# Extra TensorE passes round two edge loops, and the split and the clearing moved into the node update of a two-layer graph network

### Which function is being tuned?

```python
h = relu(layernorm(x))
m = relu(concat(h[src], edge_attr_16) @ w1a + b1a) @ w1b + b1b
agg = segment_sum(m, dst) / maximum(count(dst), 1)
x = x + relu(concat(h, agg) @ w2a + b2a) @ w2b + b2b

h = relu(layernorm(x))
m = relu(h[src] + edge_attr_32)
x = x + (1 + eps) * h + segment_sum(m, dst)
```

### What does the change do?

- In the last iteration of each edge loop, every chunk that has no later pick to sum gets 14 passes (`stream_passes`) whose result nobody reads, and 10 more stand ahead of the last scatter.
- In the update each batch but the last three gets one float32 product of 384 columns into a free bank. In the finish two passes stand between one step of the turns and the next.
- The split of `hidden` for layer 1 moves from the start of layer 1 into the update: VectorE masks, ScalarE copies the high part, GpSimd subtracts for the low part.
- The clearing of `sums` for layer 1, one memset on GpSimd after the last mean, becomes a strided ScalarE copy in each batch. Part of the clearing for layer 0 moves from ScalarE to VectorE.
- The first owner rows of layer 1 are loaded in the update. Two blocks end without a drain of GpSimd.

The diff, cut to its core:

```diff
@@
     OUT_BANKS = 7
+    FREE_BANK = 7
+    DRAIN_PASSES, WARM_BLOCKS, OUT_PASSES = 10, 8, 2
     LATE_ENDS = (20, 40, 60, 80, 92, 100)
     PLACES = ITERS * PICK_ROWS
+    SUM_COLS = N + 2 * WINDOW
     WIDES = 3
@@
                     act.wait_ge(places_ready, 1)
-                    for first, end in ((0, SCRATCH_EDGES), (SCRATCH_ROWS, SCRATCH)):
-                        nc.scalar.copy(sums[:, first:end], zero_col[:, 0:1].broadcast_to([P, end - first]))
+                    nc.scalar.copy(sums[:, 0:SCRATCH_EDGES], zero_col[:, 0:1].broadcast_to([P, SCRATCH_EDGES]))
                     act.wait_ge(edge_weights_in, 16 * N_EDGE_WEIGHTS)
@@
                     dve.wait_ge(places_ready, 1)
+                    dve.wait_ge(codes_turned, 2)
+                    nc.vector.memset(sums[:, SCRATCH_ROWS:SCRATCH], 0.0)
@@
+            idle_pick = NPICKS - 2 if layer == 0 else 0
             picks_ahead = [sum(pick.slot < k - 1 for pick in picks) - (k == 0) if layer == 0
@@
-            with nc.Block() as block:
+            with nc.Block(no_gpsimd_drain=True) as block:
                 @block.sync
@@
                         sp.wait_ge(owners_out, ROWS_MOVED)
-                    for b in range(len(batches)):
-                        load_owners(layer, b, 0)
+                        for b in range(len(batches)):
+                            load_owners(layer, b, 0)
                     for k in range(1, SLOTS):
@@
                                     sum_pieces(n, later)
+                            else:
+                                pe.wait_ge(pieces_placed, NPICKS * i + (NPICKS + idle_pick + 1))
+                                stream_passes(pick_home[idle_pick], len(products_of_a_pick))
                             if layer == 0 and not (last and k + 1 >= SLOTS):
@@
                                          start=True, stop=True).then_inc(w_mean_made, 1)
-                    else:
-                        pe.wait_ge(parts_split["split"], LN_STEPS)
-                        pe.wait_ge(parts_split["high_copied"], LN_STEPS)
                     for k in range(LOOK):
@@
                     chunks(ITERS - 1, last=True)
+                    stream_passes(pick_home[idle_pick], DRAIN_PASSES)
                     scatter(SLOTS - 1, ITERS - 1)
@@
                             last.then_inc(turned, 1)
+                            if q + 1 < OUT_BATCHES:
+                                stream_passes(FREE_BANK, OUT_PASSES)
@@
                         make_hots(0, 0)
-                        for step in range(LN_STEPS):
-                            keep_high(act, masked, step, parts_split)
                         make_hots(1, 0)
@@
                     else:
-                        for step in range(LN_STEPS):
-                            mask_high(dve, masked, step, None, parts_split)
-                            keep_low(nc.vector, dve, masked, step, parts_split)
-
@@
+        def stream_passes(home, passes):
+            for _ in range(passes):
+                nc.tensor.matmul(bank[home][:, 0:PIECE * D],
+                                 part_high[0:NP, 0:GROUP, :].rearrange("p b f -> p (b f)"),
+                                 part_high[0:NP, 0:PIECE, :].rearrange("p b f -> p (b f)"), start=True, stop=True)
@@
             hidden_out = sem("hidden_out")
-            cleared = sem("cleared")
             LATE_STEPS = len(LATE_ENDS)
+            parts = split_semaphores(1)
+            masked = [sb(f"masked_late{s}", [P, LN_BLOCKS, D], scope=scope) for s in range(2)]
+            SPLIT_AFTER = 4
+            split_last = [step for step in range(LATE_STEPS) if last_batch[step] + SPLIT_AFTER >= BATCHES]
+            def masked_late(step):
+                b = late_blocks(step)
+                return masked[step % 2][0:NP, 0:b.stop - b.start, :]
@@
                             mean(q + AHEAD)
+                            nc.tensor.matmul(bank[FREE_BANK][0:NP, 0:WARM_BLOCKS * H2], ident[0:NP, 0:NP],
+                                             self_part[0:NP, 0:WARM_BLOCKS, :].rearrange("p b n -> p (b n)"),
+                                             start=True, stop=True)
@@
+                    def clear_sums(q):
+                        act.wait_ge(means, q + 1)
+                        nc.scalar.copy(sums[0:D, 0:N].rearrange("f (p b) -> f p b", b=BLOCKS)[:, :, blocks(q)],
+                                       spread(zero_col[0:D, 0:1].broadcast_to([D, NP]), BATCH, 2))
+                    def keep_late_high(step):
+                        act.wait_ge(parts["masked"], step + 1)
+                        nc.scalar.copy(part_high[0:NP, late_blocks(step), :], masked_late(step)
+                                       ).then_inc(parts["high_copied"], 1)
+                    nc.scalar.copy(sums[0:D, N:SUM_COLS], zero_col[0:D, 0:1].broadcast_to([D, SUM_COLS - N]))
                     rectify(0)
@@
                                        ).then_inc(turned_copied, 1)
+                        clear_sums(q)
                                 root(act, step, norm, late_blocks)
+                            if q == last_batch[step] + SPLIT_AFTER:
+                                keep_late_high(step)
                     square(act, squares, LATE_STEPS - 1, norm, late_blocks)
                     root(act, LATE_STEPS - 1, norm, late_blocks)
+                    for step in split_last:
+                        keep_late_high(step)
@@
+                    def mask_late_high(step):
+                        dve.wait_ge(normed, step + 1)
+                        if step >= 2:
+                            dve.wait_ge(parts["split"], step - 1)
+                            dve.wait_ge(parts["high_copied"], step - 1)
+                        nc.vector.tensor_scalar(masked_late(step).bitcast(I32),
+                                                hidden[0:NP, late_blocks(step), :].bitcast(I32),
+                                                HIGH_BITS, HIGH_BITS, ALU.arith_shift_right,
+                                                ALU.logical_shift_left).then_inc(parts["masked"], 1)
@@
                                 centre(dve, step, norm, late_blocks)
+                            if q == last_batch[step] + SPLIT_AFTER:
+                                mask_late_high(step)
                     scale(dve, LATE_STEPS - 2, norm, late_blocks)
                     scale(dve, LATE_STEPS - 1, norm, late_blocks)
+                    for step in split_last:
+                        mask_late_high(step)
                     load_first_indices(sp, 1)
+                    for b in range(len(BATCHES_OF_PICKS[1])):
+                        load_owners(1, b, 0)
                     for step in range(LATE_STEPS):
@@
-                    pool.wait_ge(means, BATCHES)
-                    nc.gpsimd.memset(sums[0:D, :], 0.0).then_inc(cleared, 1)
-                    pool.wait_ge(cleared, 1)
+                    for step in range(LATE_STEPS):
+                        pool.wait_ge(parts["masked"], step + 1)
+                        b = late_blocks(step)
+                        nc.gpsimd.tensor_tensor(part_low[0:NP, b, :], hidden[0:NP, b, :], masked_late(step),
+                                                ALU.subtract).then_inc(parts["split"], 1)
+                    pool.wait_ge(parts["split"], LATE_STEPS)
```

More of the change, by code:

```diff
@@ L119, in gnn_kernel @@
         stats = sb("stats", [P, 4, BLOCKS])
-        sums = sb("sums", [P, N + 2 * WINDOW])
+        sums = sb("sums", [P, SUM_COLS])
         w_msg = sb("w_msg", [P, GROUP, H1])
@@ L208, in gnn_kernel @@
         SCRATCH = SCRATCH_ROWS + 5 * PLACES
-        assert SCRATCH <= N + 2 * WINDOW
+        assert SCRATCH <= SUM_COLS
         sources = sums[:, 0:SCRATCH_EDGES].bitcast(I32).rearrange("p (i k t) -> p i k t", k=SLOTS, t=TILES)
@@ L505, in _ @@
                     pool.wait_ge(tail_fills, 1)
-                    nc.gpsimd.memset(sums[:, SCRATCH:N + 2 * WINDOW], 0.0).then_inc(tail_fills, 1)
+                    nc.gpsimd.memset(sums[:, SCRATCH:SUM_COLS], 0.0).then_inc(tail_fills, 1)
                     for k in range(SLOTS):
@@ L682, in sum_near_windows @@
             owner_hot = sb(f"owner_hot{layer}", [P, PIECES * NPICKS * P], F32R, scope=scope)
-            masked = sb("masked1", [P, LN_BLOCKS, D], scope=scope) if layer else None
-            parts_split = split_semaphores(1) if layer else None
             places_flat = places[:, :, :].rearrange("p i r -> p (i r)")
```

### Where does the old version spend its time?

The page is one execution under the profiler, slowest core; times in us unless marked ns, Lnnn a source line. Parts: engine busy times, 40 slices in busy tenths (PEclk is TensorE's granted clock), DMA queues, the critical chain, the costliest instruction groups (busy, mean ns, idle before and its releaser), DMA issues. The chain is left out here.

```text
span 6311.4 us, 136774 instructions
## 1 busy us (share of the span) xinstructions
PE 6015.8 (95%) x34208; PEld 4698.4 (74%) x34209; DVE 3829.5 (61%) x6765; ACT 4048.1 (64%) x8654; POOL 4646.0 (74%) x4907
## 2 busy tenths in 40 slices
PE   7999999999999999999979999999999999999999
PEld 5777777777777777777767777777777777777777
DVE  6665555555555555555556666666666666666665
ACT  5776666666666666666636666666666666666664
POOL 5777777777777777777737777777777777777776
PEclk9999999999999999999959999999999999999998
DMA  4323222222222223222312222222222222222222
GB/s 112 63 61 62 62 61 61 62 61 61 62 61 61 61 61 61 62 61 61 62 29 47 48 47 48 47 47 48 47 48 48 47 48 48 46 48 47 48 48 44
DMA packets 604226, 348.15 MB, mean 55 GB/s; under 512 B 293306, under 2 KB 561931, under 8 KB 603936
## 3 DMA queue, kind: packets, MB, share of 16 engines
q0 software_dynamic: 156000, 162.10, 14.2%
q1 hardware_dynamic: 447974, 185.62, 12.8%
q10 hardware_dynamic: 218, 0.05, 0.0%
HBM read 338.84 MB, written 8.39 MB: 55 GB/s over the span
## 5 line engine op out<-in xcount | busy, mean ns | idle before, releaser
L829 PE MATMUL bank<-part_high,owner_hot 125*128 125x512 f32 (+1 forms) x9625 | 3692.1, 391 | 246.2 <-ACT owner_hot L932 189.5
L829 PE MATMUL bank<-part_low,owner_hot 125*128 125x512 f32 (+1 forms) x9625 | 3500.5, 378 | 0.0
L810 POOL DMA_INDIRECT gathered<-projected_rows,index x2500 | 2368.1, 947 | 777.1 <-issue 747.3
L810 POOL DMA_INDIRECT gathered<-hidden_rows,index x2375 | 2253.5, 949 | 742.0 <-issue 689.4
L829 PEld LDWEIGHTS bank<-part_high,owner_hot 125*128 125x128 f32 x9625 | 1818.9, 189 | 652.4 <-issue 173.7
L927 ACT ACTIVATE owner_hot<-owner_in,minus_piece 125x256 fp32r<-125x256 f32 (+2 forms) x5250 | 2081.9, 477 | 22.0 <-DMA owner_in<-owner_rows 12.5
L829 PEld LDWEIGHTS bank<-part_low,owner_hot 125*128 125x128 f32 x9625 | 1818.4, 189 | 317.7 <-issue 0.2
L858 PEld LDWEIGHTS bank<-onehot,message 128*97 128x97 f32 (+1 forms) x12500 | 967.0, 138 | 402.4 <-issue 389.8
L952 ACT ACTIVATE message<-gathered 128x384 f32<-128x384 f32 (+1 forms) x1250 | 530.6, 425 | 1096.3 <-DVE gathered L1080 1093.0
L932 ACT ACTIVATE owner_hot<-owner_hot 125x1792 fp32r<-125x1792 f32 x750 | 1181.4, 1575 | 23.8
L1044 DVE SCALAR_TENSOR_TENSOR placed_rows<-window_f,places,bank 128x512 f32<-128x512 f32 x1375 | 1022.1, 743 | 159.6 <-PE bank L829 159.5
(11 more groups left out here) (104 smaller groups left out, 774.4 us busy)
## 6 DMA issues: line engine op xcount, KB each, us to landing
edge_r<-in_edge SPq DMA_DIRECT2D x625, 80.0 KB
owner_in<-owner_rows SPq DMA_DIRECT2D x375, 128.0 KB, 3.0
gathered<-projected_rows,index POOLq DMA_INDIRECT x2500
gathered<-hidden_rows,index POOLq DMA_INDIRECT x2375
edge_r<-in_edge SPq DMA_DIRECT2D x625, 40.0 KB
owner_in<-owner_rows SPq DMA_DIRECT2D x125, 192.0 KB, 3.1
index<-in_src_cols SPq DMA_DIRECT2D x1250, 2.5 KB
owner_in<-owner_rows SPq DMA_DIRECT2D x250, 64.0 KB, 3.0
```

The costliest lines, as they stand in the source:

```text
L810: pool.indirect_dma_start(gathered_rows(k, row)[:, t, :], None, table, bass.IndirectOffsetOnAxis(ap=index[k][:, t:t + 1], axis=0)).then_in ...
L829: last = nc.tensor.matmul(bank[pick_home[n]][:, 0:(b.stop - b.start) * D], pick_hot(n, j), part[0:NP, b, :].rearrange("p b f -> p (b f)"), ...
```

### How fast was the old version?

| | before |
|---|---|
| time, median of 3 runs | 6311.48 us (6311.46 to 6313.99) |
| profiled execution: its own time | 6313.13 us |
| profiled execution: span | 6311.4 us, mean granted clock 0.985 |
| TensorE matmul busy | 6015.8 us (95%) |
| GpSimd busy | 4646.0 us (74%) |
| ScalarE busy | 4048.1 us (64%) |
| VectorE busy | 3829.5 us (61%) |
| first mean pass of the update, first product of layer 1 | at 3202.87 us, at 3309.84 us |

### Did it help?

Run time stayed within half a per cent, up by 0.41%.

The changed kernel takes 6339.31 us (median of 8 runs) against 6313.45 us before (8 runs): ratio 1.0041, 95% interval 1.003 to 1.0052, so slower by 26 us, a small loss but clear of the noise. The profiled execution has a span of 6334.8 us against 6311.4, 23.4 us more.

What follows compares the result with a forecast made beforehand. It took GpSimd's gathers to pace the edge loops and TensorE at half clock the update. Clearing -7, split and loads -9, update -7, finish -7, scatter passes +1 to 2, block ends -1: about -29 us, 6282 us, range 6264 to 6322.

Steps and rivals of the forecast that it cites:

- What bounds the update: Update between the two edge loops: paced by TensorE at half clock, busy 10.00 us of 10.
- the forecast's worse case: Update: clock stays at 0.50 and each of 22 warm passes adds 1.6 us to a full TensorE.
- The clearing off GpSimd, about -7: Closing chain of the update: 10.61 us memset goes to ScalarE, freeing a VectorE operation that took 7.50 us; about -7 us.
- The split and the loads moved, -9: Start of layer 1: first product waits for the hot rows alone, some 11 us sooner; -9 us at the pace.
- The shorter block ends, -1: Block ends: shortening them gives 1 us back.
- The update at full clock, -7: Update: TensorE's 2.9 us a batch halve, VectorE then sets about 2.6; -7 us, clock held given 6 in 10.
- The finish, -7: Finish: 23.09 us of turns at 0.50 halve, 18 passes of 0.23 give 4 back; -7 us.
- The passes ahead of the last scatters, 1 to 2: Ends of the edge loops: idle passes ahead of the last scatters cost 1 to 2 us.
- The strongest way to the other side: Clock stays 0.50: passes add 35 us in update, 8 in finish, against 16 won; about 6336; slower given 0.22.

### Why was the prediction wrong?

The forecast was 6282 us, 29 us faster, with a range of 6264 to 6322; the kernel took 6339.31 us, slower than the kernel before by 26. **The main cause: the extra pass in 22 of the 25 update batches runs at the low clock on a TensorE that is already busy without a gap, and costs 29 us; the passes between the turns cost 10 more.** With the update's passes alone taken out the changed kernel took 6310.67 us, with the finish's alone taken out 6328.94, with these and the loops' passes out 6295.89, 19 us less than the kernel before beside it.

Point by point:

- *What bounds the update.* Said: TensorE at half clock. That was right, and it is why the passes hurt: where TensorE is busy 10.00 us of 10, whatever is added comes straight on top: 1.38 us a batch (4.35 against 2.97), where the forecast's worse case had 1.6.
- *The clearing off GpSimd, about -7.* Right in mechanism, too large by some 2 to 3 us. The VectorE operation that took 7.50 us beside the memset took 0.17, but the stretch from the last mean pass to the first gather of layer 1 fell only by 3.6 us (by 4.8 without any extra pass, 19.4 to 14.6). By the rows of the trace the split took back the rest, which was not tested by itself: ScalarE's copy of the high part stood ahead of its copy of the last turn and waited 3.11 us for VectorE's mask, and TensorE's last output product waited 3.16 us for that turn (2.59 without passes). The prediction priced the masks only in the pace of a batch, not at the end of the update.
- *The split and the loads moved, -9.* Right in mechanism, and about in size: from the first gather of layer 1 to the first turn the changed kernel needed 8.2 us less, and its variants without the update's, without the finish's and without any passes 5.6, 7.5 and 7.9 less. The first product comes 4.6 us after the first gather where it came 15.3 after it, and GpSimd's wait of 10.00 us for it is gone.
- *The shorter block ends, -1.* Too small: TensorE's idle time before the first mean pass fell from 4.63 to 1.95 us, 2.7 us. That this is due to the block end, which no longer drains GpSimd, was not tested by itself.
- *The update at full clock, -7.* **This is the step that failed, in two places.** The first was the condition, to which I gave 6 in 10: that the passes hold the clock or bring it back. In the last loop iterations they did hold it (1.00 where it had been 0.72), but it fell as the update began, and one pass of 384 columns a batch never raised it: 0.50 throughout, +29 us instead of -7. The idle time of 2 us at that place, of the kind the forecast feared, does not decide it alone. In the kernel with eight such passes ahead of the first mean the clock was still 1.00 after the same idle time, and fell only after some 4 us of mean passes without a gap; with the same passes and adjacent columns it fell just as that idle time ended. In the finish of the changed kernel it fell among the turns, without a gap. What exactly lets it fall stays open. The second was the price: "at full clock TensorE's 2.9 us a batch halve". In a kernel with five passes a batch instead of one the clock rose to 1.00, and the eight mean passes, two thirds of a batch, still took 1.98 us. They load their weights from every hundredth column of the sums, and that read sets their rate: in the same kernel with adjacent columns they took 1.02 us at the same clock, and one load 189 ns instead of 323. So the trade could not pay even with the clock held. A batch with five passes takes 5.71 us at full clock (from 3242.62 to 3248.33) and a pass there 0.66 (the five from 3244.44 to 3247.73; forecast 0.8), so one with a single pass would take 5.71 - 4 x 0.66 = 3.07 us, an estimate, against 2.97 at half clock without any.
- *The finish, -7.* Failed in the same way. The first ten turns of the changed kernel ran at a clock of 1.00 and took 2.47 us, as long as the later ones at 0.50 (2.49). With the passes a step took 3.58 us instead of 2.29, and the stretch grew by 11.1 us; with these passes alone taken out the hundred turns took 23.10 us, against 23.09 before.
- *The passes ahead of the last scatters, 1 to 2.* Somewhat too small. The last scatter of layer 1 waits 3.3 us behind them and then runs 0.5 us faster, that of layer 0 waits 1.6 us and runs 0.9 faster: some 3.5 us lost by these rows. The timed runs leave some 3 us for both loops together, which they don't resolve.
- *The strongest way to the other side.* It was named with its mechanism and came out: 35 us in the update (29 measured), 8 in the finish (10 to 11 measured), against 16 us won by the clearing, the split and the loads. Of these 16 the traces show 12 to 13 (4.8 and 7.9 without passes); all that is not a pass won 19, because the stretch up to the first mean pass shortened too, which that sum left out. Its terms add up to some 6338 and not to the 6336 it gave, against 6339.31 measured. That the total came so close is in part luck, as the errors of its terms cancel. What was wrong was its weight, and the belief that the other branch would gain at all.

The trace of the kernel before held a warning. In the update its weight loads were busy 9.92 us of 10, as long as the products, so that the loads and not the 49 columns of a product filled the time. That row alone does not say how they go at the full clock: with adjacent columns the loads were busy 9.47 us of 10 at the low clock, and these products did halve at the full one. But nothing in the trace showed a load from scattered columns at the full clock, and the prediction halved the batch without asking what it is made of. The Trainium skill, page "SBUF — State Buffer", section "Door 1: The DMA port swizzle (why `[64,N]` ≈ `[32,N]`)", says that SBUF has lines of 16 bytes and that every access that goes on to a new line pays. The reads here are 400 bytes apart, and the runs agree: 1.98 us with them and 1.02 without, both at 1.00. The Trainium skill, page "TensorE: Matmul & The Clock Gate", section "Part 1: The HAM clock gate", gives the full clock to an array after sustained activity. Here a TensorE that the profile counts as busy 10.00 us of 10 stayed at 0.50 for 100 us, so what the profile counts as busy can't stand for that activity; the measurement decides.

### What carries over to other kernels?

Before paying TensorE passes for a higher clock, find one of the products that are to gain at that clock, or measure it there: a weight load from scattered columns, like these 400 bytes apart, may not gain at all. And price the passes at the low clock too, for on a TensorE without idle time they are added in full until the clock rises, which it need not do. When a change bundles such a bet with plain moves off the critical path, time it without the bet: here the moves alone gave 0.9971 and the passes turned that into 1.0041.

### What did the runs show of the hardware?

- Products whose float32 weights are read one element of every hundred from SBUF went at the same rate at either clock: eight mean passes 1.98 us at 1.00 and 1.99 at 0.50, one load 323 and 327 ns. With adjacent columns they took 1.02 us at 1.00 and 1.86 at 0.50 (one load 189 and 332 ns), and ten turns 1.27 us against 2.47 at 1.00.
- A granted clock of 0.50 lasted through the whole update though the profile counts TensorE busy without a gap, with short products alone and also with one pass of 384 columns a batch. With five it was 1.00.
- The clock fell from 1.00 to 0.50 twice among short products on scattered columns without a gap in TensorE's busy time: within 3208 to 3209 in the kernel with five passes a batch, and within 6301 to 6302 in the changed kernel. The 1.98 us without work ahead of the first had left it at 1.00, while in the kernel with adjacent columns the clock fell just as 1.95 us of the same kind ended.
- With adjacent reads the same eight passes a step kept the finish at 1.00, where with scattered reads the clock went up and down between 0.50 and 1.00.
- A VectorE operation on 125x12 float32 took 7.50 us beside GpSimd's memset of 32x12628, and 0.17 where no memset ran. One gather on GpSimd took 4.02 us before and 4.23 after instead of 0.94, each time beside a VectorE operation of 3.5 us on 125x3200.
